# Layer norm's negated mean and variance by sums along the row on VectorE, the query's factor in the exponential

## What was changed

The negated mean and the variance plus epsilon are made by tensor_reduce in place of tensor_scalar. The aggregated statistics get a third column that is set to epsilon once, at the start, so that the variance plus epsilon is a sum of two neighbouring numbers. The multiplication of the variance by 32 is gone in the pass that runs here; the factor is the scale of the exponential's activation instead. The wide pass keeps the multiplication, as an instruction of its own. K_LIMIT, the bound above which the check of the data sends the keys to the wide pass, goes from 7500 to 1300.

```diff
-K_LIMIT = 7500.0
+K_LIMIT = 1300.0
...
-    Q_SCALE_SQ = 1.0 / DH
+    Q_SCALE = DH ** -0.5
...
-        mv = sb("mv", [P, 2 * R, 2, 2], F32)
+        mv = sb("mv", [P, 2 * R, 2, 3], F32)
...
                         act.activation(probs[:, j % NPB, :], bank32(SCORES[j % 2]), ACT.Exp,
-                                       bias=key_bias[:, n:n + 1] if is_wide else exp_bias[:, b:b + 1]
+                                       bias=key_bias[:, n:n + 1] if is_wide else exp_bias[:, b:b + 1],
+                                       scale=1.0 if is_wide else Q_SCALE
                                        ).then_inc(exp_done, 1)
...
-                                mine(dve.bn_aggr(mv[:, small(which, h), i, :], stats[:, small(which, h), i, :]))
+                                mine(dve.bn_aggr(mv[:, small(which, h), i, 0:2], stats[:, small(which, h), i, :]))
                         wait_mine()
                         at = slice(small(which, halves[0]), small(which, halves[-1]) + 1)
                         if which == 2 or norm1_on_pool((step[0].replace("stats", "norm1"), r)):
-                            mine(dve.tensor_scalar(neg_mean[:, at, :], mv[:, at, :, 0], -1.0, None, ALU.mult))
-                        dve.tensor_scalar(var_eps[:, at, :], mv[:, at, :, 1], LN_EPS,
-                                          1.0 / Q_SCALE_SQ if which == 1 else 1.0, ALU.add, ALU.mult
-                                          ).then_inc(var_ready, 1)
+                            mine(dve.tensor_reduce(neg_mean[:, at, :], mv[:, at, :, 0:1], AX.X, ALU.add, negate=True))
+                        ins = dve.tensor_reduce(var_eps[:, at, :], mv[:, at, :, 1:3], AX.X, ALU.add)
+                        if is_wide and which == 1:
+                            mine(ins)
+                            wait_mine()
+                            ins = dve.tensor_scalar(var_eps[:, at, :], var_eps[:, at, :], float(DH), None, ALU.mult)
+                        ins.then_inc(var_ready, 1)
...
+            mine(dve.memset(mv[:, :, :, 2:3], LN_EPS))
             dve.memset(max_cols16[:, :, :].rearrange("p t k -> p (t k)").bitcast(F32), 0.0).then_inc(zeros_written, 1)
```

## What the kernel has to compute

```python
# x: (4, 512, 256), ctx: (4, 512, 512), mask: (4, 512)
n = layernorm(x)                                  # (x - mean) / sqrt(var + 1e-5) along each row of 256
Q = split_heads(n, 8) * 32 ** -0.5
K, V = split_heads(ctx[..., :256]), split_heads(ctx[..., 256:])
logits = einsum('bhqd,bhkd->bhqk', Q, K) + b + -1e30 * (1 - mask)
x = x + tanh(g_xattn) * merge_heads(softmax(logits) @ V)
n = layernorm(x)
h = silu(n @ wg.T) * (n @ wu.T)                   # hidden width 768, weights are integers / 127
x = x + tanh(g_ffn) * (h @ wd.T)
```

## Baseline

| | |
|---|---|
| time, median of 3 | 140.33 us (140.13 to 140.43) |
| the profiled execution's own time | 140.51 us |
| its span in the profile | 138.6 us |
| TensorE busy | 128.6 us (93%), 1276 matmuls |
| VectorE busy | 107.7 us (78%), 294 instructions |
| ScalarE busy | 90.8 us (66%) |
| GpSimd busy | 94.3 us (68%) |
| the chain that ended last | PE 69%, DVE 10%, POOL 9%, issue 5%, ACT 3%, DMA 2% |

### One profiled run, no edit

The page is one execution under the profiler, slowest core; times in us unless marked ns, Lnnn a source line. Parts: engine busy times, 40 slices in busy tenths (PEclk is TensorE's granted clock), DMA queues, the critical chain, the costliest instruction groups (busy, mean ns, idle before and its releaser), DMA issues.

```text
span 138.6 us, 3742 instructions
## 1 busy us (share of the span) xinstructions
PE 128.6 (93%) x1276; PEld 97.5 (70%) x1276; DVE 107.7 (78%) x294; ACT 90.8 (66%) x206; POOL 94.3 (68%) x146
## 2 busy tenths in 40 slices
PE   7819999998999998999999999999999999999980
PEld 2315574665767797698599877988676987888870
DVE  0899999679994879969988987798096897967632
ACT  3317897974987875979764959648697534735510
POOL 7365839687987799949786781497357878925450
PEclk9995999999999999999999999999999999999997
DMA  4859995990589740470030803000440350020122
GB/s 136 264 175 366 376 313 118 190 195 2 104 141 102 139 88 5 80 147 5 2 76 5 154 0 76 5 0 0 101 131 0 63 171 0 2 80 15 61 90 85
DMA packets 32033, 14.08 MB, mean 102 GB/s; under 512 B 25588, under 2 KB 31240, under 8 KB 32008
## 3 DMA queue, kind: packets, MB, share of 16 engines
q1 hardware_dynamic: 31968, 13.77, 42.1%
q10 hardware_dynamic: 40, 0.01, 0.1%
HBM read 5.52 MB, written 2.10 MB: 55 GB/s over the span
## 4 chain that ended last, share of the span: by engine, by line
PE 69%; DVE 10%; POOL 9%; issue 5%; ACT 3%; DMA 2%; POOLq 0%; DVEq 0%
PE ps L1453 27%; PE ps L1479 12%; PE ps L1379 5%; PE ps L1385 4%; PE ps L1355 4%; PE ps L1357 4%; PE ps L1399 4%; PE ps L1310 3%; POOL norm L667 3%; DMA x_sb<-in_x_dram 2%; DVE stats L954 2%; PE ps L1218 2%; POOL rstd L656 2%; POOL q_parts L686 2%; DVE h L1160 2%
## 5 line engine op out<-in xcount | busy, mean ns | idle before, releaser
L1453 PE MATMUL ps<-n_t,w_gu_t 128*128 128x256 f16 x384 | 48.4, 273 | 0.7 <-DVE h L1160 0.7
L1453 PEld LDWEIGHTS ps<-n_t,w_gu_t 128*128 128x128 f16 x384 | 36.5, 98 | 7.5 <-DVE h L1160 2.6
L703 POOL TENSOR_TENSOR h<-h 128x256 f16<-128x256 f32 x48 | 32.0, 680 | 12.6 <-ACT h L874 12.4
L865 ACT ACTIVATE tanh_h<-ps 128x256 f32<-128x256 f32 x48 | 18.3, 385 | 18.5 <-PE ps L1453 17.9
L1149 DVE SCALAR_TENSOR_TENSOR gated<-tanh_h,ps 128x256 f32<-128x256 f32 x48 | 19.9, 415 | 8.6 <-ACT tanh_h L865 8.3
L1479 PE MATMUL ps<-w_d_t,h 128*128 128x256 f16 x192 | 26.2, 273 | 0.0
L817 ACT ACTIVATE probs<-ps,exp_bias 128x512 f32<-128x512 f32 x32 | 21.1, 688 | 2.4 <-PE ps L1357 2.2
L1160 DVE SCALAR_TENSOR_TENSOR h<-ps,gated 128x256 f32<-128x256 f32 x48 | 20.4, 424 | 1.7
L874 ACT ACTIVATE h<-h 128x256 f16<-128x256 f32 x48 | 19.0, 414 | 3.9 <-DVE h L1160 3.2
L1105 DVE TENSOR_REDUCE max_cols<-ps 128x4 f16<-128x512 f32 x32 | 20.7, 680 | 0.7 <-PE ps L1310 0.6
L1479 PEld LDWEIGHTS ps<-w_d_t,h 128*128 128x128 f16 x192 | 18.3, 98 | 3.2 <-issue 0.8
(11 more groups left out here) (100 smaller groups left out, 186.8 us busy)
## 6 DMA issues: line engine op xcount, KB each, us to landing
x_sb<-in_x_dram SPq DMA_DIRECT2D x8, 256.0 KB, 6.1
out_dram<-x_sb SPq DMA_DIRECT2D x8, 256.0 KB, 2.3
kv<-in_ctx_dram SPq DMA_DIRECT2D x4, 256.0 KB, 6.6
w_raw<-in_L_ffn_w_gate_dram SPq DMA_DIRECT2D x1, 768.0 KB, 7.4
w_raw<-in_L_ffn_w_up_dram SPq DMA_DIRECT2D x1, 768.0 KB, 9.1
w_raw<-in_L_ffn_w_down_dram SPq DMA_DIRECT2D x1, 768.0 KB, 8.5
q_stacks<-q_parts SPq DMA_TRANSPOSE x12, 3.3
n_t<-norm SPq DMA_TRANSPOSE x7, 3.1
```

The costliest lines, as they stand in the source:

```text
L703: pool.tensor_tensor(h16[:, r % 2, m, 1, :], h32[:, n % NHB, :], h16[:, r % 2, m, 0, :], ALU.subtract).then_inc(h_low, 1)
L1453: ins = pe.matmul(dst, lhs, rhs, start=(w == 0 and (k, l) == terms[0]), stop=(k, l) == terms[-1], skip_group_check=True)
```

## Forecast, written ahead of the run

The prediction took TensorE, busy for 93% of the span, to bound the kernel. Gains of 0.4 at the start, 0.4 at 52.65 us and 0.1 elsewhere, less 0.2 for collisions, gave 140.3 - 0.7 = 139.6 us, range 138.8 to 140.5.

## Timing with the edit

Run time went down by 1.4%.

| | before | after |
|---|---|---|
| time, median | 140.25 us (140.13 to 140.43, 4 runs) | 138.26 us (137.98 to 138.94, 4 runs) |
| ratio, 95% interval | | 0.9864 (0.9822 to 0.9906) |
| the same, measured twice more | 140.08 and 140.15 us | 137.99 us, 0.9863 (0.9840 to 0.9885), and 138.45 us, 0.9872 (0.9840 to 0.9903) |

The account below looks back on a forecast made before the run.

Parts of the forecast that it names:

- All other places together bring 0.1, since TensorE covers them.: All places besides the start and 52.65 us: the shorter instructions there were to save 0.1 us together, TensorE covering them.
- TensorE's weights waited only 0.48 us; I count 0.4.: Negation at 52.65 us: 1.04 us shorter, but TensorE's weights waited 0.48 us for the product behind it; 0.4 us saved.
- At the start I count 0.4.: Variance from 8.09 us: about 0.78 us shorter, key's subtraction and first real matmul sooner; query's part follows less; 0.4 us saved.
- Less 0.2 for new collisions.: Whole kernel: 0.2 us taken off the gain, as every order is fixed and later instructions can be held in turn.
- the first term: The saving of 0.4 us counted at the start, from the shorter variance at 8 us.
- The hold by GpSimd: VectorE's small tensor_scalar instructions are held while GpSimd has the memory's port; sums along the row, some 0.16 us, are not.
- The memset and the factor in the exponential: The epsilon column's setting at the start and the factor's new place in the exponential were to cost nothing.

## Afterwards

### Why the prediction was wrong

The direction and the mechanism were right and the size was too small: 0.7 us was forecast (139.6 us, 138.8 to 140.5), and 2.0 us was measured (138.26 us). The prediction's sum was 0.4 us at the start, 0.4 us at 52 us, 0.1 us in all other places, less 0.2 us for new collisions.

**The main cause of the gain.** VectorE's small tensor_scalar instructions for the negated mean and the variance were held while a GpSimd instruction ran beside them, and TensorE ended up waiting for what stood behind them in VectorE's order, above all in the second layer norm. One negation took 1.20 us beside GpSimd's subtraction; the same instruction took 0.17 us when that subtraction was moved away, and as a sum along the row it took 0.15 us with the subtraction still there. With the sums in the second norm alone the kernel took 138.71 us against 140.30, 1.59 of the 2.0 us, and TensorE went from its first hidden-layer matmul to its last matmul in 94.24 us instead of 95.73. The Trainium skill (SBUF — State Buffer, Who interferes with whom) says that copies, casts and tensor_scalar can enter modes that take a pair of ports shared with GpSimd, that a VectorE instruction with two SBUF inputs contends with GpSimd's reads, and that on trn2 tensor_reduce never contends. The traces agree: tensor_scalar 1.20 us, a copy of 0.41 us held to 1.35, a tensor_tensor with two SBUF inputs in the place of the tensor_scalar 1.19 us, the sum 0.15 us.

**"All other places together bring 0.1, since TensorE covers them."** This step failed most: it put at 0.1 us what measured 0.73 and more. Besides the place at 52 us TensorE's matmuls came sooner by 0.17 us near 33 us, 0.18 us at 66 us and 0.38 us at 115 us, 0.73 us together. Where TensorE's clock stays at 2.4 GHz another 0.36 us at 15 us comes to it. The kernel before had rows at 113 us that spoke against the step:

```profile
113.35 0.67 POOL L703 TENSOR_TENSOR h<-h 128x256 f16<-128x256 f32 x1 [0.83 <-ACT h L874]
...
113.44 0.60 DVE L962 TENSOR_SCALAR neg_mean<-mv 128x2 f32<-128x2 f32 x1
...
114.95 0.72 PE L1453 MATMUL ps<-n_t,w_gu_t 128*128 128x256 f16 x5 [0.22 <-DVE h L1160]
```

The negation is 0.43 us longer than the 0.17 it takes alone, TensorE (L1453) names 0.22 us of idle time until VectorE's product h (L1160), and 0.38 us came back. A busy share of 93% says that TensorE rarely idles; it does not say that a late VectorE is covered where it does. And with a fixed order in which TensorE binds nearly everywhere, each stall that goes stays gone: the shift of the matmuls grew from stall to stall and never fell back after 34 us.

**"TensorE's weights waited only 0.48 us; I count 0.4."** This is the term for the negation at 52.65 us, 1.04 us longer than alone, behind which VectorE makes the product h; only then is the PSUM bank free into which TensorE's next hidden-layer matmul writes. Too small by half. With the sums at that single step the kernel took 139.32 us against 140.08, and TensorE needed 94.83 us in place of 95.73 from its first hidden-layer matmul to its last matmul, 0.90 less. The 0.48 us was the idle time of the matmul's row and not, as the prediction says, of the weights': the weight load's own row says 0.65 us. In the trace matmuls overlap (four of them start 0.055 us apart and show 0.39 us together), and idle time is counted from the modelled end of the last one, 0.17 us after the point at which the next could have started. The same 0.16 to 0.17 us was missing at each of the three stalls: 0.48 of 0.65, 0.22 of 0.38, 0.02 of 0.18. The stall at 66 us is all but invisible as idle time. A further 0.24 us came in the two microseconds behind the stall at 52 us.

**"At the start I count 0.4."** The variance at 8 us, 0.94 us long, was to become 0.78 us shorter, and the key's subtraction and the first real matmul to come sooner with it. Wrong at the place named. With the sums at that step alone the kernel took 140.41 us against 140.15: no gain. The hold passed to the next instruction, the key's subtraction with two SBUF inputs, which went from 0.68 to 1.39 us beside the same GpSimd subtraction. In the first norm as a whole the sums brought 0.44 us (139.86 against 140.30), by later places: 0.17 us near 33 us, and 0.36 us at 15 us in executions in which TensorE's clock stays at 2.4 GHz near 10 to 15 us (139.41 against 140.06 us there, 140.38 against 140.41 where it falls). At 15 us TensorE then waits 1.17 us for VectorE's copy behind a held negation of 0.62 us, and 0.81 us behind the sum; at the lower clock it does not wait there at all. That 0.36 us lies near the 0.4 counted is luck: another instruction gives it, at another place. With the sums in the steps at 14 and 20 us alone the interval reached from no gain to 0.5 us, so how much each step brings by itself stays open.

**"Less 0.2 for new collisions."** The collision came, but at the start, where it cancelled the first term. Behind it there was none that cost TensorE anything. The danger was real all the same: with GpSimd's subtraction moved in the kernel before in place of the sums, 0.89 us were won from 54 us on and 0.66 lost by 59 us to a held copy, and the kernel stayed at 140.01 us against 140.08.

**What held.** The sums take 0.146 to 0.158 us (0.16 forecast). The hold by GpSimd, read from two long instructions, was the right mechanism. (The prediction calls the mean of the negations far above the least; the row it names gives the median, 0.205 us, and the mean is 0.46 us.) The memset and the factor in the exponential cost nothing that shows: with both instructions in the old form and all else changed the kernel took 140.29 us against 140.31. Neither sum is worth much alone (140.13 and 140.14 us), since the hold then moves to the other instruction of the pair. The prediction spoke of them together and had no need to say so, but whoever makes such a change by halves would find nothing and give it up.

**The balance.** The terms were 0.4 at the start, 0.4 at 52 us and 0.1 elsewhere, less 0.2. The traces have 0, 0.89 and 0.73 (1.09 where the clock stays up), less 0: 1.6 to 2.0 us. The changed kernel's executions were 1.8 us faster at the lower clock and 2.05 at the full one.

### What to carry to other kernels

When a tiny VectorE instruction has a longest time far above its shortest, lay its long ones beside GpSimd's instructions; if they end together, change the form (a sum along the row here), and change every instruction behind it that would inherit the hold, or put one before it that is not held. To price it, go through all places where the hold occurs, and at each compare the start of TensorE's next matmul with the pace of those before it, or read the weight load's idle time: a matmul's idle time left out 0.16 to 0.17 us of each of three stalls here. Where TensorE binds nearly everywhere, the stalls add up and are not given back.

### What the runs showed of the hardware that was not expected

- A tensor_scalar on two numbers per partition was held for up to 1.04 us by a GpSimd instruction. The hold goes by the length of GpSimd's instruction and not by the size of VectorE's: beside subtractions of 1.16 us two numbers lost 1.04 us and a copy of 1024 numbers 0.94, beside a GpSimd instruction of 0.67 us two numbers lost 0.43.
- A VectorE instruction that is recorded 0.02 us before GpSimd's (52.65 and 52.67 us) was also held until that one ended, so the recorded start of a held instruction need not be the start of its work. Which of the two was really first the profile does not show.
- GpSimd's power seems to show the reverse. It takes 0.71 us alone, 1.07 and 1.15 us near 9 us, where it began beside the key's subtraction on VectorE, and 0.70 us there when that subtraction was moved ahead.
- TensorE's lower clock near 10 to 14 us (granted 0.66 of full over 10 to 15 us) comes in some executions and not in others of the same kernel. Executions with it were longer by 0.35 us in the kernel before and by 0.6 us in the changed one; one reason for the difference is the stall at 15 us, which the sums shorten and which the traces show only at the full clock.
